# Relative attention with each head's keys padded with zeros to 128 rows

**Profile.** One profiled execution on the slowest core, in us unless ns is written; L12 is line 12 of the kernel. 1 busy time (PEld: TensorE's weight loads), 2 busy tenths in 40 slices (PEclk: granted clock), 3 DMA queues, 4 the chain that ended last, 5 costly groups with the idle time before them and its releaser, 6 DMA issues.

```text
span 4237.7 us, 168613 instructions
## 1 busy us (share of the span) xinstructions
PE 3848.4 (91%) x68864; PEld 2931.3 (69%) x68864; DVE 3266.7 (77%) x7028; ACT 2189.1 (52%) x3918; POOL 2424.0 (57%) x2902
## 2 busy tenths in 40 slices
PE   4999996999988999989999889999889998899998
PEld 2555554778766777757787667787577876687775
DVE  4554453999867899769898678998688996799986
ACT  2444443556644665535566445665355664466652
POOL 1222221778734777708787347887177773488770
PEclk8877776999999999999999899999999999999999
DMA  2000000222211222102222112222022221122220
GB/s 45 6 6 11 6 6 24 62 60 59 56 46 37 56 58 62 49 23 64 59 57 56 46 34 57 59 56 56 23 61 56 61 59 46 32 62 56 59 54 21
DMA packets 155115, 191.49 MB, mean 45 GB/s; under 512 B 56390, under 2 KB 77892, under 8 KB 153540
## 3 DMA queue, kind: packets, MB, share of 16 engines
q1 hardware_dynamic: 154308, 180.27, 16.8%
HBM read 22.61 MB, written 2.10 MB: 6 GB/s over the span
## 4 chain that ended last, share of the span: by engine, by line
PE 73%; DVE 5%; issue 3%; ACT 1%; POOL 0%; DVEq 0%; DMA 0%; SPq 0%; ACTq 0%; POOLq 0%
PE PS L1203 17%; PE PS L1189 9%; PE PS L1323 9%; PE PS L1227 8%; PE PS L1191 8%; PE PS L1190 7%; PE PS L1213 7%; PE PS L1373 3%; PE PS L1317 2%; PE PS L1351 1%; PE PS L1339 1%; PE PS L1344 1%; DVE ss L1600 1%; DVE t L1593 1%; DVE m L1605 1%
## 5 line engine op out<-in xcount | busy, mean ns | idle before, releaser
L1141 POOL TENSOR_TENSOR t<-t 128x1024 f32<-128x1024 f32 x384 | 908.8, 2373 | 344.2 <-DVE t L1595 343.8
L1425 ACT ACTIVATE va<-PS 128x512 f32<-128x512 f32 x384 | 230.1, 599 | 1004.2 <-PE PS L1191 1004.0
L1146 POOL TENSOR_TENSOR t<-t,rn 128x1024 f32<-128x1024 f32 x384 | 723.9, 1907 | 31.0 <-POOL rn L145 31.0
L1189 PE MATMUL PS<-w_hi,xh 128*128 128x512 f32 x1152 | 519.1, 451 | 76.6 <-DVE xl L1037 63.2
L1593 DVE TENSOR_TENSOR t<-PS,rope 128x512 f32<-128x512 f32 x768 | 521.3, 679 | 25.3 <-ACT sq L1456 24.6
L1203 PE MATMUL PS<-constants,t 128*128 128x128 f32 x3072 | 451.9, 282 | 23.7 <-POOL t L1146 23.7
L1456 ACT ACTIVATE sq<-PS 128x512 f32<-128x512 f32 x768 | 455.5, 594 | 31.7 <-PE PS L1191 11.4
L1191 PE MATMUL PS<-w_lo,xh 128*128 128x512 f32 x1152 | 464.5, 403 | 0.0
L1190 PE MATMUL PS<-w_hi,xl 128*128 128x512 f32 x1152 | 463.2, 402 | 0.0
L1600 DVE TENSOR_REDUCE ss<-sq 128x16 f32<-128x1024 f32 x384 | 447.9, 1206 | 0.0
L1203 PEld LDWEIGHTS PS<-constants,t 128*128 128x128 f32 x3072 | 359.9, 144 | 70.9 <-POOL t L1146 26.4
(11 more groups left out here) (170 smaller groups left out, 8061.7 us busy)
## 6 DMA issues: line engine op xcount, KB each, us to landing
vs<-va SPq DMA_DIRECT2D x768, 130.0 KB
vs<-va SPq DMA_DIRECT2D x768, 65.0 KB
t<-in_L_ffn_Wqkv SPq DMA_DIRECT2D x6, 1536.0 KB, 6.4
w_out<-in_L_ffn_Wo SPq DMA_DIRECT2D x6, 512.0 KB, 7.5
a_normed<-in_L_attn_x SPq DMA_DIRECT2D x8, 256.0 KB, 4.7
a_xa<-a_normed SPq DMA_DIRECT2D x8, 256.0 KB, 3.3
a_xo<-in_L_attn_x SPq DMA_DIRECT2D x8, 256.0 KB, 3.0
out<-total SPq DMA_DIRECT2D x8, 256.0 KB, 3.5
```

The source lines that it names most:

```text
L1141: pool.tensor_tensor(mine[:, i, :], mine[:, i, :], t2[:, i, :], ALU.add).then_inc(done, 1)
L1146: pool.tensor_tensor(h, h, bc(rn[:, H * i:H * (i + 1)], 2, HB), ALU.mult).then_inc(done, 1)
L1189: pe.matmul(out, hi, w_hi, start=True, stop=False)
```

**Old kernel.**

- time, median of 3: 4220.64 us (4217.25 to 4225.48)
- profiled execution, time and span: 4239.69 us, 4237.7 us
- relative attention, about: 50 to 710 us of the span
- TensorE busy from 100 to 300, 300 to 500, 500 to 700 us: 186.28, 187.98, 182.91 us
- granted TensorE clock in these (1.00 is 2.4 GHz): 0.82, 0.76, 0.78
- VectorE, ScalarE, GpSimd busy from 300 to 500 us: 97.58, 86.97, 44.79 us
- granted clock from 800 to 1000 us, in the second part: 1.00
- pieces of scores (line 520) on TensorE, 300 to 500 us: 74.4 us of its busy time

**Task.**

```python
def _L0_attn_ref(x, W_q, b_q, W_k, b_k, W_v, b_v, W_o, b_o, rel_k_table, rel_v_table):
    B, S, E = x.shape                      # 8, 512, 128
    H, D = (NUM_HEADS, HEAD_DIM)           # 16, 8
    scale = jnp.sqrt(jnp.asarray(D, x.dtype))
    Qh = (x @ W_q + b_q).reshape(B, S, H, D).transpose(0, 2, 1, 3)
    Kh = (x @ W_k + b_k).reshape(B, S, H, D).transpose(0, 2, 1, 3)
    Vh = (x @ W_v + b_v).reshape(B, S, H, D).transpose(0, 2, 1, 3)
    idx = _rel_index(S, S)                 # clip(k - q, -2, 2) + 2
    scores = jnp.einsum('bhqd,bhkd->bhqk', Qh, Kh)
    scores = (scores + jnp.einsum('bhqd,qkd->bhqk', Qh, rel_k_table[idx])) / scale
    scores = jnp.where(causal[None, None], scores, -1000000000.0)
    attn = jax.nn.softmax(scores, axis=-1)
    out = jnp.einsum('bhqk,bhkd->bhqd', attn, Vh)
    out = out + jnp.einsum('bhqk,qkd->bhqd', attn, rel_v_table[idx])
    return out.transpose(0, 2, 1, 3).reshape(B, S, E) @ W_o + b_o
...
x = x + _L0_attn_ref(xn, ...) + _L0_ffn_ref(xn, ...)
```

**Change tried.** Every head's keys get a tile of 128 rows of their own, in which the other three heads' strips are zero. A score piece is then a product over all 128 rows of that tile with the queries of all four heads, and the zeros take the other heads out; the number of pieces and their columns stay the same. GpSimd joins the keys in four operations of 32 rows in place of one of 128. VectorE zeroes the four times larger key tile at the start. The second buffer of the negated maxima (`neg`) and the tiles `num` and `far_v_bias` go; `on` and a part of `bias` take the place of the tiles.

```diff
@@ -223,6 +223,7 @@
         NG = H // G
         GROUPS = B * NG
         TILES = (2, 1, 3, 0)
+        JOINS = 1 + G
         PLACE = {qt: i for i, qt in enumerate(TILES)}
         FAR_AT = {0: 4 * P, 1: 7 * P, 2: 9 * P}
         normed = sb("a_normed", [P, B, TPS, D])
...
@@ -235,12 +236,12 @@
         bias = sb("a_bias", [P, 4, D])
         rel = sb("a_rel", [P, 2, 3, HA])
         near_bias = sb("a_near_bias", [P, 5, D])
-        far_v_bias = sb("a_far_v_bias", [P, D])
+        far_v_bias = bias[:, 2, :]
         xa = sb("a_xa", [P, TPS, D])
         xo = sb("a_xo", [P, TPS, D])
         xT = sb("a_xT", [P, N + 1])
         qT = sb("a_qT", [P, NG, N], F32R)
-        kT = sb("a_kT", [P, NG, N], F32R)
+        kT = sb("a_kT", [P, NG, G, N], F32R)
         qm = sb("a_qm", [P, 2, N], F32R)
         high = sb("a_high", [P, 2, N], F32R)
         lowT = sb("a_lowT", [P, 2, N])
@@ -251,14 +252,13 @@
         sm = sb("a_sm", [P, TPS, H])
         maxima = sb("a_maxima", [P, 2, G, TPS, 4])
         top = sb("a_top", [P, G, TPS])
-        neg = sb("a_neg", [P, 2, TPS, G, 32], F32R)
+        neg = sb("a_neg", [P, TPS, G, 32], F32R)
         d01 = sb("a_d01", [P, 2, TPS, H])
         p01 = sb("a_p01", [P, 2, TPS, H])
         p_sum = sb("a_p_sum", [P, TPS, H])
         pv_near = sb("a_pv_near", [P, 2, TPS, D])
         probs = sb("a_probs", [P, G, 10 * P])
         sumsT = sb("a_sumsT", [P, NG, N])
-        num = sb("a_num", [P, TPS, D])
         den = sb("a_den", [P, TPS, H])
         rden = sb("a_rden", [P, TPS, H])
         on = sb("a_on", [P, TPS, D])
@@ -419,13 +419,20 @@
                 wait_m_used(pool, ("x", s))
                 pool.tensor_copy(state[:, s, :], xT[:]).then_inc(state_made, 1)
 
-            def join(y, i):
-                g = y % NG
-                wait_used(pool, ("proj", y, i))
+            def join_queries(y):
+                wait_used(pool, ("proj", y, 0))
                 if y >= NG:
                     wait_used(pool, ("turn", y - NG, 5))
-                target, n = ((qT[:, g, :], N), (kT[:, g, 1:N], N - 1))[i]
-                pool.tensor_tensor(target, high[:, i, 0:n].bitcast(F32), lowT[:, i, 0:n], ALU.add).then_inc(joined, 1)
+                pool.tensor_tensor(qT[:, y % NG, :], high[:, 0, :].bitcast(F32), lowT[:, 0, :], ALU.add).then_inc(joined, 1)
+
+            def join_keys(y):
+                wait_used(pool, ("proj", y, 1))
+                for r in range(G):
+                    rows = slice(32 * r, 32 * (r + 1))
+                    pool.wait_ge(joined, JOINS * y + 1 + r)
+                    pool.tensor_tensor(kT[rows, y % NG, r, 1:N], high[rows, 1, 0:N - 1].bitcast(F32), lowT[rows, 1, 0:N - 1],
+                                       ALU.add).then_inc(joined, 1)
+                pool.wait_ge(joined, JOINS * (y + 1))
 
             def add_bias(s):
                 pool.wait_ge(xo_in, 16 * s + 16)
...
@@ -459,7 +466,8 @@
             for n, (i, r) in enumerate(((0, 2), (1, 2), (0, 1), (1, 1))):
                 pool.tensor_tensor(per_head(near_bias[:, 1 + n, :]), per_head(bias[:, 1 + i, :]),
                                    bc(rel[:, i, r, :], 1, H), ALU.add).then_inc(bias_made, 1)
-            pool.tensor_tensor(per_head(far_v_bias[:]), per_head(bias[:, 2, :]), bc(rel[:, 1, 0, :], 1, H),
+            pool.wait_ge(bias_made, 5)
+            pool.tensor_tensor(per_head(far_v_bias), per_head(far_v_bias), bc(rel[:, 1, 0, :], 1, H),
                                ALU.add).then_inc(bias_made, 1)
             pool.tensor_tensor(b_pad[:, 1, :], b_pad[:, 1, :], r_pad[:].broadcast_to([P, NG]), ALU.add).then_inc(bias_made, 1)
             pool.wait_ge(bias_made, 7)
@@ -468,12 +476,13 @@
             pool.tensor_tensor(b_low[:], b_low[:], bc(rank["const"][:, C_ONE:C_ONE + 2], 2, NG), ALU.add).then_inc(bias_made, 1)
             pool.tensor_tensor(b_pad[:], b_pad[:], bc(part[:, 2:4], 2, NG), ALU.mult).then_inc(bias_made, 1)
             keep_state(0)
-            for i in range(2):
-                join(0, i)
+            pool.wait_ge(filled_in, 3 + G)
+            join_queries(0)
+            join_keys(0)
             near_products(0)
             for y in (1, 2):
-                for i in range(2):
-                    join(y, i)
+                join_queries(y)
+                join_keys(y)
             for y in range(GROUPS):
                 s, p = divmod(y, NG)
                 if p == 1 and s + 1 < B:
@@ -481,13 +490,13 @@
                 if p == 3:
                     add_bias(s)
                 if y + 3 < GROUPS:
-                    join(y + 3, 0)
+                    join_queries(y + 3)
                 if p == 2 and s + 1 < B:
                     near_products(s + 1)
                 if p == 3:
                     near_values(s)
                 if y + 3 < GROUPS:
-                    join(y + 3, 1)
+                    join_keys(y + 3)
 
         @block.tensor
         def _(pe):
@@ -515,57 +524,54 @@
                 pe.matmul(bank(me, 1)[:, 0:2 * D], xT[:, P * qt:P * (qt + 1)], w_all[:, D:3 * D],
                           start=True, stop=True).then_inc(filled(me), 1)
 
-            def score(target, r, left, right, start):
-                rows = slice(32 * r, 32 * (r + 1))
-                return pe.matmul(target, left[rows, :], right[rows, :], start=start, stop=True, skip_group_check=True)
-
-            def diagonal(me, heads, mask, left, right, tiles):
+            def score(target, left, right, start):
+                return pe.matmul(target, left, right, start=start, stop=True, skip_group_check=True)
+
+            def diagonal(me, mask, left, right, tiles):
                 for a in range(2):
                     pe.matmul(bank(me, a).rearrange("p (t c) -> p t c", t=TPS), rank["id_bf"][:], bc(mask, 1, TPS),
                               start=True, stop=False, skip_group_check=True)
                 for n, t in enumerate(tiles):
-                    for a, r in enumerate(heads):
-                        done = score(bank(me, a)[:, P * n:P * (n + 1)], r, left(t, t + 1), right(t, t + 1), False)
+                    for a in range(2):
+                        done = score(bank(me, a)[:, P * n:P * (n + 1)], left(a, t, t + 1), right(a, t, t + 1), False)
                 return done
 
             def natural(y, j):
                 me = ("nat", y, j)
                 g = y % NG
-                heads = (2 * (j % 2), 2 * (j % 2) + 1)
                 if j == 0:
-                    pe.wait_ge(joined, 2 * (y + 1))
+                    pe.wait_ge(joined, JOINS * (y + 1))
                 wait_slot(pe, me)
-                q = lambda t, n: qT[:, g, P * t:P * n]
-                k = lambda t, n: kT[:, g, P * t:P * n]
+                q = lambda a, t, n: qT[:, g, P * t:P * n]
+                k = lambda a, t, n: kT[:, g, 2 * (j % 2) + a, P * t:P * n]
                 if j < 2:
-                    done = diagonal(me, heads, far_mask, q, k, TILES)
+                    done = diagonal(me, far_mask, q, k, TILES)
                 elif j < 4:
-                    for a, r in enumerate(heads):
-                        done = score(bank(me, a)[:, 0:3 * P], r, q(3, 4), k(0, 3), True)
+                    for a in range(2):
+                        done = score(bank(me, a)[:, 0:3 * P], q(a, 3, 4), k(a, 0, 3), True)
                 else:
                     for at, t in ((0, 2), (2, 1)):
-                        for a, r in enumerate(heads):
-                            done = score(bank(me, a)[:, P * at:P * (at + t)], r, q(t, t + 1), k(0, t), True)
+                        for a in range(2):
+                            done = score(bank(me, a)[:, P * at:P * (at + t)], q(a, t, t + 1), k(a, 0, t), True)
                 done.then_inc(filled(me), 1)
 
             def turned(y, j):
                 me = ("turn", y, j)
                 g = y % NG
-                heads = (2 * (j % 2), 2 * (j % 2) + 1)
                 if j == 0:
                     wait_m_used(pe, ("neg", y))
                 wait_slot(pe, me)
-                k = lambda t, n: kT[:, g, P * t:P * n]
-                q = lambda t, n: qm[:, y % 2, P * t:P * n]
+                k = lambda a, t, n: kT[:, g, 2 * (j % 2) + a, P * t:P * n]
+                q = lambda a, t, n: qm[:, y % 2, P * t:P * n]
                 if j < 2:
-                    done = diagonal(me, heads, far_mask_t, k, q, range(TPS))
+                    done = diagonal(me, far_mask_t, k, q, range(TPS))
                 elif j < 4:
-                    for a, r in enumerate(heads):
-                        done = score(bank(me, a)[:, 0:3 * P], r, k(0, 1), q(1, 4), True)
+                    for a in range(2):
+                        done = score(bank(me, a)[:, 0:3 * P], k(a, 0, 1), q(a, 1, 4), True)
                 else:
                     for at, t in ((0, 1), (2, 2)):
-                        for a, r in enumerate(heads):
-                            done = score(bank(me, a)[:, P * at:P * (at + 3 - t)], r, k(t, t + 1), q(t + 1, 4), True)
```

(31 more changed lines are left out.)

**Effect.** Run time went down by 1.2%.

| | before | after |
|---|---|---|
| time, median of 4 | 4218.94 us (4213.01 to 4225.48) | 4168.59 us (4165.3 to 4176.48) |
| ratio, 95% interval | | 0.9883 (0.9862 to 0.9904) |
| first matmul of the relative attention | 50.60 us | 53.27 us |
| first matmul of the second part | 738.79 us | 686.82 us |

The kernel became 1.2% faster, 50 us by the medians. All of it lies in the relative attention, behind which the second part starts 52 us earlier. (The spans of the two profiled executions differ by 73 us; the other 21 us lie in the second part, which is the same code: it took 3499 us in the profile of the kernel before and 3471 to 3478 us in the profiles of the kernel after and of the four experiments.)

What follows compares the result with a forecast made beforehand. TensorE was taken to set the time in the relative attention. 152 us of added score work, less 110 for the clock and 20 for gaps, plus a few at the start, gave 4252 us, between 4185 and 4350 us.

Steps and rivals of the forecast that it cites:

- The step on the clock: Relative attention: full-height pieces raise the granted clock from 0.78 to about 0.95, shrinking 660 us by some 110 us.
- the size of the added score work: Relative attention: score pieces no longer run side by side, 4.5 us more for each of 32 groups, 144 us, becoming 152.
- The gaps: Relative attention: slower scores fill about 20 of 40 us of TensorE's gaps, which are waits for score slots.
- The start: Start of the kernel: zeroing the larger key buffer delays it a little, a few us.
- The way named for a faster end: Relative attention: clock 1.0 throughout, short pieces no dearer per column; 106 us added against 136 and 20 us, kernel 4175 us.
- The time named for an unmoved clock: Relative attention: if the clock does not move, the kernel takes about 4370 us.
- the three main terms: Relative attention: 152 us of added score work, less 110 us from the clock, less 20 us of gaps filled.

**Why the prediction was wrong.**

It forecast 4252 us, 30 us slower, from 152 us of added score work, 110 us given back by a higher clock, 20 us of gaps filled, and a few us at the start. The kernel took 4168.59 us against 4218.94 us, a ratio of 0.9883.

**The main cause of the gain is TensorE's clock, raised by the 128 rows.** In the relative attention the granted clock was 0.77 before and 0.95 after, and the matmuls that the change does not touch, masks aside, took 264 us in place of 355 us for the same 245 us of work at full speed (busy time multiplied by the granted clock). With all else of the change kept but the products put back on 32 rows, the clock from 100 to 600 us fell from 0.98 to 0.79 and the kernel took 4225.15 us. That a busier engine is not the reason shows where as many pieces of as many columns ran on 32 rows, one after another: TensorE was busy 493 of 500 us against 473 in the changed kernel, at a clock of 0.67, and the kernel took 4408.94 us. The Trainium skill, "TensorE: Matmul & The Clock Gate", Part 1, says that a monitor sets the clock by how busy TensorE has lately been; if busy is read as the profile's busy share, this run does not agree, and the measurement decides. Not all 32-row pieces weigh alike: with 128 rows only for the pieces of 128 columns on the diagonal the clock from 100 to 600 us was 0.84, and with 128 rows only for the longer pieces it was 0.97, though 75 us of work was left on 32 rows in either and the rows changed between successive products about as often (216 and 256 times). What in the longer pieces holds the clock down stays open.

**The step on the clock was right.** It expected a clock of about 0.95, which came, and some 110 us from it; the work of before, 459 us at full speed, would take 484 us at the busy time's mean clock of after (533 / 561 = 0.95) and took 607 us, so 124 us. The prediction called it a guess from TensorE standing at half clock without a gap, and no row gave the value of 0.95, so that the number fits is partly luck; that full-height pieces raise the clock is what the runs bore out.

**The step that failed is the size of the added score work.** It put 4.5 us on each of 32 groups of four heads, 144 us at full clock, for score pieces (products of queries and keys) that no longer run side by side. Measured, the attention's work rose from 459 to 533 us: 74 us, or 2.3 us for each group, which at 0.95 are 78 us in place of 152. So the sum is 78 - 124 - 8 for the gaps + 2.7 at the start, some 51 us faster, and the second part started 52 us earlier. Two readings made the error, in about equal parts.

First, the diagonal slots, four of the twelve score steps of a group. Each consists of two masks (products over 128 rows that write the causal mask) and eight pieces of 128 columns. The prediction compared the pieces alone, 0.59 us with 32 rows against 1.03 us, which is what came. But it left out what happens to the masks ahead of them. TensorE's timeline of the kernel before (start, duration, line, operation, shapes, count) has these masks, whose pieces start at 457.49 us and are followed by the next masks at 458.08 us:

```profile
456.95 0.61 PE L524 MATMUL a_SL<-mask_bf,id_bf 128*128 128x512 bf16 x2
```

The same of the kernel after, mask, pieces, mask:

```profile
409.03 0.61 PE L532 MATMUL a_SL<-mask_bf,id_bf 128*128 128x512 bf16 x2
409.28 1.19 PE L528 MATMUL a_SL<-a_qm,a_kT 128*128 128x128 f32 x8
410.31 0.61 PE L532 MATMUL a_SL<-mask_bf,id_bf 128*128 128x512 bf16 x2
```

And in the run with the pieces on 32 rows, no two of them side by side:

```profile
449.86 0.60 PE L540 MATMUL a_SL<-mask_bf,id_bf 128*128 128x512 bf16 x2
450.39 1.11 PE L528 MATMUL a_SL<-a_qm,a_kT 32*128 32x128 f32 x8
451.43 0.60 PE L540 MATMUL a_SL<-mask_bf,id_bf 128*128 128x512 bf16 x2
```

From the start of the masks to the start of the pieces it is 0.54 us before and 0.25 us after, and it is 0.53 us again with 32-row pieces one after another, which themselves take 1.04 us, as the 128-row pieces do. So a slot that mixes heights pays some 0.28 us for it, and no longer does when all products have 128 rows. A whole slot, from masks to the next masks, went from 1.13 to 1.29 us (medians of 80 and 84 slots at full clock), by 0.16 us and not by 0.44 us; over 4 x 32 slots that is 36 us of the error. The Trainium skill, "TensorEngine Tiling (Array Packing)", Key Properties, says that a change of the tiling mode drains TensorE; the trace agrees, with these 0.28 us.

Second, the longer slots, the other eight steps, of 768 columns each. They were priced at 402 ns for 512 columns, the mean duration of a record in the second part. But the records overlap: three such matmuls, in the second part of the kernel before at full clock, last 0.40 us each and start 0.24 us apart (start, duration, line, operation, shapes, count):

```profile
744.02 0.40 PE L1189 MATMUL PS<-w_hi,xh 128*128 128x512 f32 x1
744.26 0.40 PE L1190 MATMUL PS<-w_hi,xl 128*128 128x512 f32 x1
744.50 0.39 PE L1191 MATMUL PS<-w_lo,xh 128*128 128x512 f32 x1
```

In the kernel after, two slots of 768 columns in the attention follow each other after 0.45 and 0.55 us, where the prediction had about 0.63 us on average:

```profile
435.74 0.61 PE L528 MATMUL a_SL<-a_kT,a_qT 128*128 128x384 f32 x2 [0.54 <-DVE a_maxima L773]
436.19 0.51 PE L528 MATMUL a_SL<-a_qm,a_kT 128*128 128x384 f32 x2
436.74 0.68 PE L528 MATMUL a_SL<-a_kT,a_qT 128*128 128x256 f32 x4
```

Before, such a slot took 0.29 us. The remaining 34 us of the error lie here (74 us less 21 us for the diagonal are 53 us, where the prediction had 87 us).

**The gaps were a smaller miss.** 20 us of them were to be filled; they went from 56 to 48 us. A likely reason is that at full clock TensorE comes to its waits sooner, which takes back a part of what the longer pieces fill: with the pieces one after another on 32 rows, at the low clock, the gaps of the attention were 30 us.

**The start costs little, as said.** With 32 rows on the new layout the kernel was 7 us slower than before. The first matmul came 2.5 us later there, behind the larger zeroing, and the first turn of the maxima 5.6 us later, behind the four joins of the keys too; how much of the 7 us each causes was not tried.

**The way named for a faster end** asked for a clock of 1.0 throughout and an added work of 106 us, and gave 4175 us. That the time came near is luck: the clock was 0.95 and not 1.0, and the added work 74 us. The time named for an unmoved clock, 4370 us, does not follow from the terms: 144 us of work at a clock of 0.78 are 185 us, which less 20 us of gaps and with the start give some 4390 us. And the three main terms leave 22 us, so that the few us at the start stand for 8 of the 30 us.

**What to carry to other kernels.**

Where TensorE is the bottleneck and shows half clock while it is never idle, look at how many rows its products use: filling the rows with zeros costs array time and can still win, because every other matmul of the stage ran at the higher clock too (the matmuls other than scores gained 101 us here, the scores cost 55 us). It need not be all pieces, and which ones is to be measured: with the longer slots alone on 128 rows the kernel took 4150.19 us, while the diagonal alone gave 4211.19 us. Price array work from start to start of whole slots, the neighbours included, and not from the mean duration of a record.

**What the runs showed of the hardware.**

- Serial products on 32 rows lowered the clock although TensorE had hardly a gap: 0.67 with 493 of 500 us busy, against 0.98 with 473 of 500 us.
- The longer score pieces on 32 rows held the clock down and those on the diagonal hardly: with 75 us of work left on 32 rows in either run, the clock was 0.84 with the longer pieces on 32 rows and 0.97 with the diagonal pieces on 32 rows.
- A slot of 128-row masks and 32-row pieces cost about 0.28 us more at full clock than one of 128 rows throughout, beside the pieces themselves (0.53 against 0.25 us from masks to pieces), whether or not the 32-row pieces then ran side by side.
- In the kernel after, the clock still fell, in five of the eight sequences, during or right behind the 32 products of 36 columns that turn the sums. The timeline, and the windows beside it (busy PE, PEld, DVE, ACT, POOL; clock):

```profile
448.47 3.71 PE L613 MATMUL a_SL<-constants,a_sumsT 128*128 128x36 f32 x32
452.01 0.60 PE L528 MATMUL a_SL<-a_kT,a_qT 128*128 128x384 f32 x2
```
```profile
448.00:450.00 2.00, 2.00 (x20) 2.00 (x20) 0.61 (x1) 1.02 (x1) 0.00 (x0) 1.00 0.03 8
450.00:452.00 2.00, 2.00 (x20) 2.00 (x20) 0.00 (x0) 0.00 (x0) 0.00 (x0) 1.00 0.00 0
452.00:454.00 2.00, 2.00 (x7) 1.15 (x7) 1.65 (x4) 0.79 (x1) 0.00 (x0) 0.64 0.00 0
454.00:456.00 2.00, 1.83 (x4) 0.66 (x3) 1.29 (x2) 0.82 (x3) 0.00 (x0) 0.50 0.00 0
```

TensorE was busy all through 448 to 454 us, and the clock is 1.00 up to 452 us, then 0.64 and 0.50.
